# Four-layer recurrent network on one Trainium2 core: the first layer's routed experts on sorted blocks, and elementwise steps moved between VectorE and ScalarE

## The diff under test

1. *Routed experts of layer 0 on sorted blocks.* They are taken out of the dense loop, which keeps the two shared experts (`shared`). `sparse0` works like sparse2, two blocks of 128 rows at a time: two transposes, four first products of 128 columns, GELU in four pieces, four second products. ScalarE also copies the transposed rows and the answers. Weights with b1 (514 columns, 257 KB) are loaded per block, 46 times, into a ring of eight. Scatter, reading, answers, gathers and weighted sums are the functions of layer 2 with a layer number: SPARSE = (0,0), (0,1), (2,0), (2,1). Norm, transposes and logits of all four blocks of layer 0 are a new stream N, and routing is per half in both layers. The zeroes for the scattered rows move from the end of the first loads to between them; TensorE no longer waits for routed weights at the start.
2. *From VectorE to ScalarE:* xn (Identity with scale and bias; VectorE makes the bias), the RMS-scaled rows of layer 2, the first step of the convolution, the absolute value and the copies of v and kg in layers 1 and 2, the copy of the attention's result in layers 1 to 3, the casts of split3.
3. *Layer 1's net:* the mean over the hidden numbers is folded into the projection's weights (`wpc`, once); GELU's output is transposed without normalisation, and the root (one for four chunks) scales the result.
4. *Smaller ones:* decay as 16 products of 512 columns in place of 64 of 128, with GpSimd making each 512 wide; linear attention's scores for four chunks at once in place of two; maxima of layer 3 in two bf16 parts, not three; the last layer's weights are loaded after layer 0.
5. All five turns of ORDER are new.

```diff
-GROUPS0 = [(8, 9)] + [(e,) for e in range(8)]
-SHARED2 = [(0,)]
+SPARSE = [(l, h) for l in (0, 2) for h in range(2)]
-N_X, PAIRS, RING = 23, 12, 5
+N_X, PAIRS = 23, 12
+RING = {0: 8, 2: 5}
...
             def attn0_decay(l, tb):
...
-                    for h in range(4):
-                        mm = pe.matmul(b[:, width(h)], lw[c % 2][:, h, :], upper, start=True, stop=True)
-                    mm.then_inc(*T.step("E", tb, c))
+                    pe.matmul(b[:], lower, lw[c % 2].rearrange("p h t -> p (h t)"), start=True, stop=True).then_inc(*T.step("E", tb, c))
...
+            def sparse0(h):
+                def first(k):
+                    u = PAIRS * h + k
+                    b = take(4 + k % 2, S, "xh", 0, u)
+                    T.wait_ge(*S.end("xs", 0, h, k))
+                    for i in range(min(2, N_X - 2 * k)):
+                        v = N_X * h + 2 * k + i
+                        T.wait_ge(*DMA[f"expert{slots(0, v)}"].end("expert", 0, v))
+                        for j in range(2):
+                            mm = pe.matmul(b[:, width(2 * i + j)], zw1[slots(0, v)][:, width(j)], xsT[k % 2][:, width(i)], start=True, stop=True)
+                    mm.then_inc(*T.step("x1", 0, u))
...
+                turned(0, h, 0)
+                yield
+                for k in range(PAIRS):
+                    if k + 1 < PAIRS:
+                        turned(0, h, k + 1)
+                        yield
+                    first(k)
+                    yield
+                    if k:
+                        second(k - 1)
+                        yield
+                second(PAIRS - 1)
+                yield
...
+                for c in range(4):
+                    a = act.activation(own[:, tb // 2, 4 * (tb % 2) + c, :] if l == 0 else xn[:, c, :], xs[:, c, :], ACT.Identity,
+                                       scale=rs[:, c:c + 1], bias=nm[:, c:c + 1])
+                a.then_inc(*S.step("xn", l, tb))
...
+                    act.copy(raw[:, j, :, 3:259], b)
+                    act.activation(xf[:, j, :].rearrange("p (b t) -> p b t", b=2), b, ACT.Identity, scale=K("conv_w", 4 * j + 3),
+                                   bias=K("conv_b", j)).then_inc(*S.step("raw", tb, j))
...
+                dve.scalar_tensor_tensor(out=wps[:], in0=banks[2][:, 0:128].unsqueeze(1).broadcast_to([128, 4, 128]), scalar=-1.0 / 512, in1=wps[:],
+                                         op0=ALU.mult, op1=ALU.add).then_inc(*V.step("wpc"))
...
-                        dve.tensor_scalar(h[:], h[:], mv1[:, k, 0:1], rs1[:, k:k + 1], ALU.subtract, ALU.mult).then_inc(*V.step("hn", tb, k))
...
+                for c in range(4):
+                    v = dve.scalar_tensor_tensor(out=acc1[:, c, :], in0=banks[6][:, width(c)], scalar=rs1[:, c:c + 1], in1=cvec[:], op0=ALU.mult, op1=ALU.add)
...
-                    for h in range(4):
-                        g = pool.tensor_scalar(lw[c % 2][:, h, :], lower, dA[:, 4 * c + h:4 * c + h + 1], None, ALU.mult)
-                    g.then_inc(*G.step("lw", tb, c))
+                    pool.tensor_tensor(lw[c % 2], upper.unsqueeze(1).broadcast_to([128, 4, 128]),
+                                       dA[:, 4 * c:4 * c + 4].unsqueeze(2).broadcast_to([128, 4, 128]), ALU.mult).then_inc(*G.step("lw", tb, c))
...
+            load("x1", x[:, 4:8, :], xd[:, 4:8, :])
...
+            zero(0)
+            for i in range(2, 4):
                 load(f"x{i}", x[:, 4 * i:4 * i + 4, :], xd[:, 4 * i:4 * i + 4, :])
+            zero(1)
```

More of the change, by code:

```diff
@@ L512, in attn0_decay @@
             def attn0_decay(l, tb):
-                xr = xT[tb]
-                T.wait_ge(*DMA["win"].all())
-                T.wait_ge(*S.end("xT", l, tb))
-                b = take(1, V, "logits", tb)
-                for c in range(4):
-                    mm = pe.matmul(b[:, 12 * c:12 * c + 12], xr[:, width(c)], win[:, 768:780], start=True, stop=True)
-                mm.then_inc(*T.step("dt", tb))
-                yield
                 T.wait_ge(*V.end("dA", tb))
@@ L594, in ternary @@
                 mm.then_inc(*T.step("cvec"))
+                yield
+                b = take(2, V, "wpc")
+                T.wait_ge(*V.end("wps"))
+                for j in range(4):
+                    mm = pe.matmul(b[:, 0:128], ones[:], wps[:, j, :], start=(j == 0), stop=(j == 3))
+                mm.then_inc(*T.step("wpc"))
             def gla_in(l, tb):
@@ L828, in ffn0 @@
                 T.wait_ge(*DMA["w0"].all())
-                T.wait_ge(*DMA["w0e"].all())
-                yield from experts(0, tb, xT[tb], w1_0, w2_0, GROUPS0, 2)
+                yield from shared(0, tb, xT[tb], w1_0, w2_0)
             def ffn2(l, tb):
@@ L834, in ffn2 @@
                 T.wait_ge(*DMA["w2"].all())
-                yield from experts(2, tb, nT[tb % 2], w1_2, w2_2, SHARED2, 4)
-            def sparse2(h):
-                def turned(k):
-                    b = take(7, S, "xs", h, k)
-                    T.wait_ge(*DMA[f"rows{k // 2 % 2}"].end("rows", h, k // 2))
-                    n = min(2, N_X - 2 * k)
-                    for i in range(n):
-                        mm = pe.transpose(b[:, width(i)], rows[k // 2 % 2][:, 2 * (k % 2) + i, :], ident)
-                    mm.then_inc(*T.step("xr", h, k))
+                yield from shared(2, tb, nT[tb % 2], w1_2, w2_2)
@@ new lines, in finish, with shared @@
+                act.activation(t, a if l == 1 else accs[l][tb], ACT.Tanh, scale=0.5).then_inc(*S.step("th", l, tb))
+            def shared(l, tb, bcol):
+                for q in range(0, 4, 1 if l == 0 else 2):
+                    yield
+                    S.wait_ge(*hid_free(l, tb, q))
+                    S.wait_ge(*T.end("first", l, tb, q))
+                    act.activation(hid(l, tb, q)[:], banks[4 + q % 2][:], ACT.Gelu if l == 0 else ACT.Relu,
+                                   bias=bcol(q)).then_inc(*S.step("h", l, tb, q))
```

1129 lines of the change are left out of this document (573 added, 556 removed), and 98 rows, old and new, of the table ORDER.

## What the kernel has to compute

```python
xn = layernorm(x)
x = x + attention_l(xn) * silu(ffn_l(xn))
```

```python
topv, topi = top_k(xf @ router_w + router_b, 2)
comb = einsum('nke,nk->ne', one_hot(topi, 8), softmax(topv))
h = gelu(einsum('nd,edh->enh', xf, w1) + b1[:, None, :])
y = einsum('enh,ehd->end', h, w2) + b2[:, None, :]
moe_out = einsum('ne,end->nd', comb, y)
```

## Baseline

| what | value |
|---|---|
| median of 3 runs | 876.76 us (875.81, 876.76, 882.02) |
| the profiled execution | 881.36 us |
| its span | 880.1 us |
| mean granted clock of TensorE | 0.92 of full speed |
| instructions | 14308 |

### Profiler output for the unedited kernel

One profiled execution on the slowest core, in us unless ns is written; L12 is line 12 of the kernel. 1 busy time (PEld: TensorE's weight loads), 2 busy tenths in 40 slices (PEclk: granted clock), 3 DMA queues, 4 the chain that ended last, 5 costly groups with the idle time before them and its releaser, 6 DMA issues.

```text
span 880.1 us, 14308 instructions
## 1 busy us (share of the span) xinstructions
PE 776.0 (88%) x5488; PEld 595.5 (68%) x5488; DVE 589.8 (67%) x1686; ACT 392.9 (45%) x724; POOL 222.4 (25%) x277
## 2 busy tenths in 40 slices
PE   2899999999989798889989988859867779998996
PEld 1478677877767665766768878659756546666764
DVE  1678788668677779785646765326765657786665
ACT  1466675568563356462235424213311044443555
POOL 1035522524311132422641333442100340000000
PEclk9999999999999689797989996978988679999999
DMA  9900000000000000000012652725794611415001
GB/s 296 337 3 2 1 1 1 1 1 1 1 1 6 19 1 0 1 1 1 28 45 85 193 175 87 259 61 152 248 251 124 140 26 39 110 31 116 3 3 48
DMA packets 52278, 63.82 MB, mean 73 GB/s; under 512 B 5409, under 2 KB 43372, under 8 KB 52204
## 3 DMA queue, kind: packets, MB, share of 16 engines
q1 hardware_dynamic: 50162, 58.71, 23.5%
q0 software_dynamic: 2048, 4.20, 1.7%
HBM read 50.37 MB, written 12.32 MB: 71 GB/s over the span
## 4 chain that ended last, share of the span: by engine, by line
PE 72%; DMA 9%; DVE 7%; ACT 5%; another core or an unknown queue 3%; issue 3%; SPq 1%; POOL 1%; DVEq 0%; ACTq 0%
PE bank L818 9%; PE bank L804 9%; PE bank L853 4%; PE bank L666 4%; PE bank L862 4%; PE bank L644 3%; DMA W<-part 3%; DMA part<-arena 3%; PE bank L484 2%; PE bank L621 2%; PE bank L613 2%; PE bank L494 2%; PE bank L753 2%; PE bank L707 2%
## 5 line engine op out<-in xcount | busy, mean ns | idle before, releaser
L804 PEld LDWEIGHTS bank<-W,h 128*128 128x128 f32 x640 | 77.7, 192 | 12.3 <-issue 8.8
L818 PE MATMUL bank<-xT,W 128*128 128x512 f32 x160 | 81.3, 618 | 3.4 <-ACT h L1161 3.4
L804 PE MATMUL bank<-W,h 128*128 128x128 f32 x640 | 82.3, 278 | 0.0
L1161 ACT ACTIVATE h<-bank,col 128x512 f32<-128x512 f32 x88 | 59.4, 686 | 46.6 <-PE bank L818 43.0
L1135 ACT ACTIVATE arena<-bank 128x512 f32<-128x512 f32 x96 | 55.4, 596 | 54.5 <-PE bank L737 44.1
L1842 DVE TENSOR_REDUCE arena<-bank 128x2 f32<-128x512 f32 (+1 forms) x96 | 63.6, 684 | 18.3 <-PE bank L709 10.3
L2105 POOL TENSOR_SCALAR W<-cst,dtb 128x128 f32<-128x128 f32 x64 | 50.5, 806 | 45.7 <-DVE dtb L1561 44.2
L853 PE MATMUL bank<-room 128*128 128x128 f32 x368 | 54.1, 294 | 8.5 <-DMA room<-in_wx 8.5
L853 PEld LDWEIGHTS bank<-room 128*128 128x128 f32 x368 | 49.0, 207 | 11.2 <-DMA room<-in_wx 10.7
L862 PE MATMUL bank<-room,h 128*128 128x128 f32 x368 | 52.0, 287 | 1.3 <-ACT h L1195 1.3
L2083 POOL TENSOR_SCALAR rs<-mv 128x4 f32<-128x4 f32 (+1 forms) x32 | 9.1, 284 | 169.4 <-DVE mv L1276 107.5
(11 more groups left out here) (377 smaller groups left out, 1968.1 us busy)
## 6 DMA issues: line engine op xcount, KB each, us to landing
room<-in_wx SPq DMA_DIRECT2D x46, 578.0 KB, 5.1
W<-part SPq DMA_DIRECT2D x12, 384.0 KB
room<-part SPq DMA_DIRECT2D x12, 384.0 KB
answer<-room SPq DMA_DIRECT2D x22, 128.0 KB, 4.4
sent<-acc SPq DMA_DIRECT2D x10, 256.0 KB, 4.4
room<-sent SPq DMA_DIRECT2D x10, 256.0 KB, 3.5
part<-arena SPq DMA_DIRECT2D x12, 128.0 KB
part<-arena SPq DMA_DIRECT2D x4, 384.0 KB
```

What stands on the lines that cost most here:

```text
L804: mm = pe.matmul(o, hid(l, tb, n, q)[:, width(c)], w2[:, es[q // nh], q % nh, :], start=(q == 0 and (n > 0 or l == 2)), stop=(q == n_mm - 1))
L818: mm = pe.matmul(b[:], w1[:, es[q // nh], width(j)], src[:], start=True, stop=True)
L1161: act.activation(hid(l, tb, n, q)[:], banks[4 + i % 2][:], ACT.Gelu if l == 0 else ACT.Relu, bias=bcol(es[q // nh], q % nh)).then_inc(*S.s ...
```

## A guess before measuring

TensorE's work was taken to bound the first layer, with waits between engines mattering later. Terms 50 + 4 + 13 + 5 + 7 = 79 off 881.4 gave 802.4, less 4.6 for the median: 798 us, range 765 to 838.

## Timing with the edit

The kernel now needs 6.7% less time.

The changed kernel took 821.67 us (815.71 to 833.45, 4 runs), beside 878.94 for the kernel before on the same chip: a ratio of 0.9326, 95% interval 0.9256 to 0.9396, 57 us less. A second set of six runs gave 821.68 and 0.9325 [0.927, 0.9381]. Single executions of one kernel lie up to 2.7% apart (806.39 to 828.39 in `e12_twelve`), which is why ratios against the kernel before stand beside every experiment; 0.01 of ratio is 8.8 us. The medians are of all executions; ratios and intervals leave out those more than 1.5% above the fastest of their kernel. The profiled execution took 821.19 us with a span of 819.9; against the span before of 880.1 that is 60.2.

The account below looks back on a forecast made before the run.

Parts of the forecast that it names:

- First layer, TensorE: First layer's routed experts on sorted blocks: TensorE's busy time falls by 64 us net, from 261.4 to about 197.
- I take 50 us: First layer's gain: 50 of TensorE's 64 us, as less dense work covers the chain through four engines; bounds 20 and 64.
- the forecast's sign of being wrong: First layer: the steps are wrong if TensorE idles there for scatters or gathers; no size given.
- At the end the 8 gathers: End of first layer: a block's gathers take 8 us on GpSimd, covered by layer two's first projections; costed at nothing.
- Rival (a), the clock: First layer: clock falls to 0.85, so the gain is 25 us, not 50; total about 835 us; chance 0.24.
- The start: 4: Kernel start: shared weights land some 4 us earlier than 16.3 us, freeing TensorE's first transposes; bounds 0 and 6.
- Second layer: 13: Second layer: folded mean and moves from VectorE to ScalarE give 13 us; bounds -5 and 26.
- Third layer: 5, bounds -5 and 15: Third layer: the same moves take some 20 us off VectorE, at 57%, and gain 5 us.
- Fourth: 7: Last layer: moved casts of the splits and the dropped third part of the maxima gain 7 us; bounds -5 and 15.
- Tables: ScalarE: table loads fall from 53 to about 37; 15 first-layer loads of 1.283 us go, 19 us, without added drain.
- Rival (c), the sorted path slower than before: First layer: sorted path is the bound, once two halves need over 281 us; total about 903 us; chance 0.05.
- (d) no effect: First layer: sorted work falls to 36%, but badly fitting turns undo it; total 877 us; chance 0.03.

Follow-up runs that it names:

- e12_twelve: The changed kernel with twelve gather buffers in place of eight for layer 0 and a weight ring of seven, not eight: median 819.93 us, ratio 0.9188.
- again: The changed kernel itself, unedited, run a second time for another profile and a tighter time: 821.68 us, ratio 0.9325.
- e14_pauses: The changed kernel with four runs of gathers or scatters broken into groups of four, one small GpSimd step between groups: 818.69 us, ratio 0.9302.
- e3_warm: The changed kernel with seven unused wide TensorE products between the landing of the constants and the first transposes: 823.52 us, ratio 0.9344.
- e2_copies_back: The changed kernel with 36 steps of layers 1 and 2 (absolute value, copies of v, kg and attention's result) back on VectorE: 838.32 us, ratio 0.9518.

## Looking back

### Why the prediction was right in its sum and wrong in its parts

57 us came where 79 were forecast, inside the range. That is luck more than insight: the first layer gave some 35 us less than its term and the third some 30 more, and the two errors cancel. Term by term:

- **First layer, TensorE: "Net 112.0 - 47.8 = 64 us less."** Some 55 us went by the windows, an estimate (see above). This term was nearly right.
- **"I take 50 us".** This is the step that failed: 16 arrived (19.3 less the start; 17 in `again`). The forecast covered it by saying that four engines at 60 to 88% would still overlap. The runs show that the bound moved: taking more TensorE or ScalarE work away gives nothing (294.0 and 295.4 at the layer's end), VectorE's gives 4.6 of 11.0 there. TensorE has 11 us unused at 100 to 160 and 12 at 240 to 280; the forecast's sign of being wrong, that TensorE idles for scatters or gathers, is not what the trace names: the longest waits are 3.5 us for VectorE (L569 for L1770) and 2.8 for ScalarE's copy of the sorted rows at 100 to 160, and 3.7 for ScalarE at 240 to 280, where ScalarE stood in the unnamed wait. What all of the missing 34 us hang on is not shown.
- **"At the end the 8 gathers ... I cost both at nothing; uncovered, each is 16 to 20 us once."** The tail from the last answer to the last block is 44 us, and an unnamed wait of 8.8 lies in it, made by the gathers themselves. No run removed the tail, so its price is open: `e14_pauses` took the wait away and the last block came no earlier. Putting it at nothing had no ground.
- **Rival (a), the clock.** 0.90 was granted in this stage, against "above 0.95" in the forecast and 0.85 in the rival; the loss to it grew by 13 us of full-speed work. In size the first layer came out nearer to the rival (25) than to the forecast, and the median of 821.67 nearer to its 835 (13 off) than to 798 (24 off). In `e3_warm` 3.4 us more of that loss, at 20 to 40, didn't arrive at the layer's end; for the rest of it, at 40 to 57 and later, nothing shows what it costs. The recorded text also reads "the clock is lowest where TensorE has gaps" out of the earlier trace rows; the rows don't say that: 0.85 at 89% busy, 0.89 at 83%. The Trainium skill, TensorE: Matmul & The Clock Gate, Part 1, says that activity releases the throttle. Here seven products more at 6 to 12 us didn't keep the full clock, and in the changed kernel TensorE was busy without a gap from 46 to 56 us at half clock before the full clock came back, so these traces don't bear it out in that simple form.
- **The start: 4.** TensorE's first wait ended at 12.9 us, not 16.3: 3.4.

```profile
PE bank L483 <- ACT own L1022: 13.3, 2, 12.9
```

- **Second layer: 13.** By the stages 0.8, and 1.9 in `again` (117.3 and 116.2 us, 118.1 before). Its block 1, though, is ready at 348.7 and not at 371.7, 23 us earlier, against 19 at the end of layer 0. What was ahead is lost at the last block, beside the scatters' run (391.7 to 412.3); there stands a wait of 11.0 that is 2.0 in `e14_pauses`, where the last block came at 404.3.
- **Third layer: 5, bounds -5 and 15.** This term was mis-sized about as much: 38, and 32.5 in `again`. From layer 1's block 1 to layer 2's block 0 it took 233.6 us before and 202.4 after, 208.2 in `again`. `e2_copies_back` puts 17 of these 25 to 31 back with the copies alone, and half of that in layer 1's blocks. I had read VectorE's 57% as room; the copies lie between a product and the next product, where the engine's share says nothing. What the other 8 to 14 us are is open: scores for four chunks at once, RMS rows and turns weren't undone one by one.
- **Fourth: 7.** It gave 2.0, and 4.4 in `again`.
- **Tables.** 39 loads in place of 53, forecast about 37. The row at 269.27 is 1.28 us long and the next activation starts at 270.57 (compare). The Trainium skill, ScalarE: Activation LUTs, What ACT_TABLE_LOAD costs, adds a drain of about 1.38; no row here shows it.
- **Rival (c), the sorted path slower than before, (d) no effect:** neither came. The two halves fit into 295 us, where (c) asked for over 281 from the places on.
- **Busy sums.** VectorE has 500, not near 470, and ScalarE 440, not near 460: VectorE lost 90 us where 120 were counted, ScalarE gained 47 where 67 were. GpSimd in the first layer has 134, forecast 136.

### What to carry to other kernels

When work is taken from the bounding engine, size the gain by what is second on the path, not by the engine's work: in the first layer 55 us of it gave 16. Copies on an engine at 60% can cost nearly their full length (16.6 us for 19), while other steps moved to the same engine cost nothing; look at who waits, then move that one. Where many indirect transfers stand in a row beside a busy TensorE, look for waits without a releaser near the end of the run, and try other steps of the same engine between the transfers. Here that took one wait from 8.8 us to 0.6 and nothing off the total that is clear of noise, since the next norm's root on GpSimd came no earlier.

### What was unexpected of the hardware

- Near the end of runs of 8 to 16 indirect transfers, 1.25 us apart, ScalarE or VectorE wait 5 to 11.5 us for a TensorE step whose products the trace has as over (first execution: over at 260.15, released at 268.18). Groups of four with 3 us between them had 0.64 in place of 8.77 there.
- GpSimd's power of 128x16 numbers takes 3.0 us and of 128x4 1.1 us, while a product over 128x512 takes 1.17.
- The granted clock was half from 27 to 57 us of the changed kernel, and full again only after TensorE had been busy without a gap from 46 us on (2.00 of each 2 us). In a second execution of the same kernel the half clock began at 33 us and ended at 56 to 58 too.
